# Ternary weights: magnitudes summed during the first attention, weights compared in halves, and rows normalised inside the second attention

**Profiler page.** One profiled execution on the slowest core, in us unless ns is written; L12 is line 12 of the kernel. 1 busy time (PEld: TensorE's weight loads), 2 busy tenths in 40 slices (PEclk: granted clock), 3 DMA queues, 4 the chain that ended last, 5 costly groups with the idle time before them and its releaser, 6 DMA issues. The chain is left out here.

```text
span 2817.0 us, 44361 instructions
## 1 busy us (share of the span) xinstructions
PE 2245.8 (80%) x15813; PEld 1186.7 (42%) x15813; DVE 1563.3 (55%) x2836; ACT 945.8 (34%) x1801; POOL 586.2 (21%) x475
## 2 busy tenths in 40 slices
PE   4788877399803897677774878999999999999994
PEld 1455554145501443344442654444444444444441
DVE  4566676478667776567774453444444544444423
ACT  2365556246723454255553232211111111111110
POOL 2021353311204200344442230111111111111102
PEclk9799988579956998878876988999999999999997
DMA  4332341533034200011112202010101011000001
GB/s 97 109 95 74 88 136 43 133 70 69 2 150 140 85 0 1 26 57 47 54 55 86 110 1 90 0 45 0 45 0 45 0 45 37 8 0 0 0 0 60
DMA packets 113822, 147.96 MB, mean 53 GB/s; under 512 B 28048, under 2 KB 79376, under 8 KB 112144
## 3 DMA queue, kind: packets, MB, share of 16 engines
q1 hardware_dynamic: 101392, 125.08, 14.5%
q10 hardware_dynamic: 9216, 12.59, 1.6%
q0 software_dynamic: 3072, 8.41, 0.8%
HBM read 110.66 MB, written 35.05 MB: 52 GB/s over the span
## 5 line engine op out<-in xcount | busy, mean ns | idle before, releaser
L1045 PE MATMUL bank<-xt,w 128*128 x3072 | 692.4, 386 | 42.9 <-POOL w L2645 38.0
L1045 PEld LDWEIGHTS bank<-xt,w 128*128 128x128 f16 x3072 | 305.2, 99 | 420.7 <-issue 70.5
L2571 DVE SCALAR_TENSOR_TENSOR inner<-bank,gelu 128x512 f32<-128x512 f32 x128 | 88.5, 691 | 596.4 <-PE bank L1045 596.4
L2508 PE MATMUL bank<-w,inner_part 128*128 128x512 f16 x1536 | 342.0, 379 | 0.0
L878 ACT ACTIVATE p_exp<-bank 128x512 f32<-128x512 f32 (+4 forms) x512 | 272.1, 532 | 205.4 <-PE bank L777 100.5
L939 DVE TENSOR_REDUCE top<-bank 128x1 f32<-128x512 f32 (+5 forms) x512 | 262.8, 543 | 110.0 <-PE bank L812 103.2
L2538 ACT ACTIVATE gelu<-bank 128x512 f32<-128x512 f32 x128 | 76.4, 597 | 693.2 <-PE bank L1045 693.0
L1009 POOL TENSOR_TENSOR p_lo<-p_exp,p_hi 128x512 f16<-128x512 f32 (+1 forms) x160 | 192.4, 1202 | 535.4 <-ACT p_hi L878 462.3
L2645 POOL TENSOR_TENSOR w<-code,s_lo 128x768 f16 x56 | 100.3, 1813 | 846.8 <-DVE w L2615 846.8
L878 ACT ACTIVATE p_hi<-bank 128x512 f16<-128x512 f32 (+4 forms) x512 | 274.7, 537 | 0.0
L2508 PEld LDWEIGHTS bank<-w,inner_part 128*128 128x128 f16 x1536 | 150.3, 98 | 181.2
(11 more groups left out here) (242 smaller groups left out, 3684.4 us busy)
## 6 DMA issues: line engine op xcount, KB each, us to landing
q_stack<-qk_parts_hi SPq DMA_DIRECT2D x64, 128.0 KB, 2.4
qk_parts_hi<-qk_part SPq DMA_DIRECT2D x48, 128.0 KB, 1.9
qk_parts_lo<-qk_part SPq DMA_DIRECT2D x48, 128.0 KB, 1.8
raw<-in_x_t SPq DMA_DIRECT2D x16, 256.0 KB, 4.7
k_stack<-qk_parts_hi SPq DMA_DIRECT2D x32, 128.0 KB, 3.1
q_stack<-qk_parts_lo SPq DMA_DIRECT2D x32, 128.0 KB, 2.7
x<-in_x SPq DMA_DIRECT2D x4, 1024.0 KB, 7.3
raw<-in_ctx ACTq DMA_DIRECT2D x16, 256.0 KB, 2.9
```

Of the source, the lines that this page charges most:

```text
L1045: last = nc.tensor.matmul(out, lhs(a, c), rhs(b, c), start=(c == 0 and n == 0), stop=(c == chunks - 1 and n == 2 and not more))
L2508: last = nc.tensor.matmul(core.psum[4 + t][:], part[p][n][:, t * P:(t + 1) * P], w[j][n % 2][q][:, (4 + n // 2) * GROUP:(5 + n // 2) * GROUP],
L2571: nc.vector.scalar_tensor_tensor(inner[n % 2][:], core.psum[2 * (n % 2) + 1][:], H_SCALE / W_SCALE, gelu[n % 2][:], ALU.mult, ALU.mult).th ...
```

**Timings so far.**

| what | number |
|---|---|
| median time | 2821.28 us |
| profiled execution, its own time and its span | 2818.83 us, 2817.0 us |
| busy in the span: PE, DVE, ACT | 80%, 55%, 34% |
| last row update of the second attention ends (DVE L1432) | 780.98 us |
| 16 row tiles scaled in the block behind it (DVE L583) | from 795.09 us, 7.39 us |
| summing magnitudes (ACT L1472), each matrix | 7.03 us |
| comparing (DVE L1494 and L1497), each matrix | 4.49 us and 8.75 us |
| second matrix in SBUF (ACT L1472 starts on it) | 825.92 us |
| third matrix asked for, in SBUF | 837.58 us, 851.46 us |
| first work of the feed-forward network (DVE L1761) | 873.51 us |

**Computes.**

```python
x = _layernorm(x + _L0_attn_ref(x, L0_attn_W_qkv, L0_attn_W_out), axis=-1)
x = _layernorm(x + _L0_xattn_ref(x, ctx_2048, ctx_2048, L0_xattn_gamma), axis=-1)
x = _layernorm(x + _L0_ffn_ref(x, L0_ffn_w_gate, L0_ffn_w_up, L0_ffn_w_down), axis=-1)
...
def _weight_quant(w):              # used for w_gate, w_up, w_down (each 512 x 2048 values)
    scale = jnp.clip(jnp.mean(jnp.abs(w)), EPS, None)
    wq = jnp.clip(jnp.round(w / scale), -1.0, 1.0) * scale
    return w + jax.lax.stop_gradient(wq - w)
```

**Change tried.** The sums of magnitudes are taken in the first attention: in each of 49 slots from step 1 on ScalarE takes the magnitudes of a 128 x 512 piece, with the sum as a by-product, and asks for the next piece into one of two buffers (48 pieces in all). The second attention normalises the rows of batches 0 to 2 in its slots of steps 3 to 5 (statistics in slots 2 and 3, the root in slot 4, scaling in slots 5 to 7) and is unrolled. The block that normalised all rows is gone; the last batch's four tiles are normalised in the block of the ternary weights, which now loads each matrix in halves into a ring of four and only compares.

```diff
@@ class RowNorm
-    def __init__(self, core, scope):
-        self.core = core
+    def __init__(self, core, scope, first=0):
+        self.core, self.first = core, first
...
     def take_stats(self, dve, t):
-        nc, k = self.core.nc, t % TB
-        stats, b = self.stats[:, 6 * k:6 * k + 6], t // TB
+        nc, k, n = self.core.nc, t % TB, t - self.first
+        stats, b = self.stats[:, 6 * k:6 * k + 6], n // TB
...
@@ Handover.scalar, run by ScalarE at the end of each slot of the first attention
         self.norm_scalar(act, step, h)
+        self.magnitudes.piece(act, Attention.HU * (step - 1) + h)
...
@@ cross_attention
+        norm = RowNorm(core, scope)
++        def scalar_slot(act, step, i, j):
+            if step >= 3 and (i, j) == (2, 0):
+                norm.take_root(act, step - 3)
+
+        def vector_slot(dve, step, i, j):
+            h, b = 2 * i + j, step - 3
+            if b < 0:
+                return
+            if i == 1:
+                for t in range(2 * j, 2 * j + 2):
+                    norm.take_stats(dve, b * TB + t)
+            for t in {5: (0,), 6: (1, 2), 7: (3,)}.get(h, ()):
+                norm.scale_row(dve, b * TB + t)
...
-                  dict(per_head=False, loads=6, parts=0, unrolled=False, sync=sync), dict(tensor=tensor, scalar=lambda act, u: None, vector=vector), scope,
-                  extra=dict(scalar=scalar_begin, gpsimd=gpsimd_begin, vector=vector_begin, tensor=tensor_begin, sync=sync_begin))
+                  dict(per_head=False, loads=6, parts=0, unrolled=True, sync=sync), dict(tensor=tensor, scalar=lambda act, u: None, vector=vector), scope,
+                  extra=dict(scalar=scalar_begin, gpsimd=gpsimd_begin, vector=vector_begin, tensor=tensor_begin, sync=sync_begin,
+                             scalar_slot=scalar_slot, vector_slot=vector_slot))
@@ new class, and ternary_weights rewritten
+class Magnitudes:
+
+
+
+
+    W, RAW = 512, 2
+
+    def __init__(self, core, ctx, matrices):
+        self.core, self.matrices = core, matrices
+        self.per = DC * matrices[0].shape[1] // self.W
+        self.sources = [w[c * P:(c + 1) * P, f:f + self.W] for w in matrices
+                        for c in range(w.shape[0] // P) for f in range(0, w.shape[1], self.W)]
+        self.sums = core.sbuf(ctx, "abs_sums", len(self.sources), F32)
+
+    def begin(self, scope):
+        core = self.core
+        self.raw = [core.sbuf(scope, "abs_raw", self.W, F32) for _ in range(self.RAW)]
+        self.loaded = [core.sem("abs_loaded") for _ in range(self.RAW)]
+        self.done = core.sem("abs_done")
+
+    def piece(self, act, slot):
+        nc, n = self.core.nc, slot - 1
+        if 0 <= n < len(self.sources):
+            raw = self.raw[n % self.RAW][:]
+            act.wait_ge(self.loaded[n % self.RAW], 16 * (n // self.RAW + 1))
+            nc.scalar.activation(raw, raw, ACT.Abs, accum_out=self.sums[:, n:n + 1]).then_inc(self.done, 1)
+        if 0 <= slot < len(self.sources):
+            if slot >= self.RAW:
+                act.wait_ge(self.done, slot - self.RAW + 1)
+            act.dma_start(self.raw[slot % self.RAW][:], self.sources[slot]).then_inc(self.loaded[slot % self.RAW], 16)
+
+
+def ternary_weights(core, scope, magnitudes, tiles, scale):
+
+
+    nc, matrices, count = core.nc, magnitudes.matrices, magnitudes.per * magnitudes.W * P
+    HALF = magnitudes.per * magnitudes.W // 2
     with ExitStack() as local:
-        raw = [core.xt[:].bitcast(F32), core.sbuf(local, "raw", cols, F32)]
-        ones = core.sbuf(local, "ones", P, F32)
-        sums = core.sbuf(local, "abs_sums", n_w, F32)
-        half = core.sbuf(local, "half_scale", 2 * n_w, F32)
-        loaded = [core.sem("w_loaded") for _ in range(2)]
-        ones_set, sum_done, total_done, scale_done, below_done, ternary_done = (
-            core.sem(n) for n in ("ones_set", "abs_sum_done", "total_done", "scale_done", "below_done", "ternary_done"))
+        xt, raw = core.xt[:].bitcast(F32), core.sbuf(local, "raw", 2 * HALF, F32)
+        ring = [tile[:, n * HALF:(n + 1) * HALF] for tile in (xt, raw) for n in range(2)]
+        ones, half = core.sbuf(local, "ones", P, F32), core.sbuf(local, "half_scale", 6, F32)
+        norm = RowNorm(core, local, NT - TB)
+        loaded = [core.sem("w_loaded") for _ in ring]
+        ones_set, total_done, sum_done, scale_done, below_done, ternary_done = (
+            core.sem(n) for n in ("ones_set", "total_done", "total_summed", "scale_done", "below_done", "ternary_done"))
         with nc.Block() as block:
             @block.sync
             def _(sp):
-                for n, (w, _, _) in enumerate(jobs):
-                    if n >= 2:
-                        sp.wait_ge(ternary_done, n - 1)
-                    sp.dma_start(raw[n % 2][:].rearrange("p (c n) -> p c n", c=w.shape[0] // P), features(w)
-                                 ).then_inc(loaded[n % 2], 16)
+                for n in range(2 * len(matrices)):
+                    src = features(matrices[n // 2])
+                    chunks = src.shape[1] // 2
+                    if n >= len(ring):
+                        sp.wait_ge(ternary_done, n - len(ring) + 1)
+                    sp.dma_start(ring[n % len(ring)].rearrange("p (c n) -> p c n", c=chunks),
+                                 src[:, n % 2 * chunks:(n % 2 + 1) * chunks, :]).then_inc(loaded[n % len(ring)], 16)
 
             @block.scalar
             def _(act):
-                for n, (_, ternary, _) in enumerate(jobs):
-                    act.wait_ge(loaded[n % 2], 16 * (n // 2 + 1))
-
-                    nc.scalar.activation(ternary, raw[n % 2][:], ACT.Abs, accum_out=sums[:, n:n + 1]).then_inc(sum_done, 1)
+                norm.take_root(act, 0)
 
             @block.tensor
             def _(pe):
                 pe.wait_ge(ones_set, 1)
-                for n in range(n_w):
-                    pe.wait_ge(sum_done, n + 1)
-                    nc.tensor.matmul(core.psum[n][:, 0:1], ones[:], sums[:, n:n + 1], start=True, stop=True
-                                     ).then_inc(total_done, 1)
+                nc.tensor.matmul(core.psum[0][:, 0:len(magnitudes.sources)], ones[:], magnitudes.sums[:], start=True, stop=True
+                                 ).then_inc(total_done, 1)
 
             @block.vector
             def _(dve):
+                def compare(n):
+                    m, r = n // 2, ring[n % len(ring)]
+                    part = tiles[m][:, n % 2 * HALF:(n % 2 + 1) * HALF]
+                    dve.wait_ge(loaded[n % len(ring)], 16 * (n // len(ring) + 1))
+                    nc.vector.tensor_scalar(part, r, half[:, 3 + m:4 + m], None, ALU.is_lt).then_inc(below_done, 1)
+                    dve.wait_ge(below_done, n + 1)
+                    nc.vector.scalar_tensor_tensor(part, r, half[:, m:m + 1], part, ALU.is_gt, ALU.subtract
+                                                   ).then_inc(ternary_done, 1)
+
                 nc.vector.memset(ones[:], 1.0).then_inc(ones_set, 1)
-                for n, (w, ternary, scale) in enumerate(jobs):
-                    dve.wait_ge(total_done, n + 1)
-                    nc.vector.tensor_scalar(scale, core.psum[n][:, 0:1], 1.0 / (cols * P), EPS, ALU.mult, ALU.max
-                                            ).then_inc(scale_done, 1)
-                    dve.wait_ge(scale_done, 3 * n + 1)
-                    for k, sign in enumerate((0.5, -0.5)):
-                        nc.vector.tensor_scalar(half[:, 2 * n + k:2 * n + k + 1], scale, sign, None, ALU.mult
-                                                ).then_inc(scale_done, 1)
-                    dve.wait_ge(scale_done, 3 * n + 3)
-                    nc.vector.tensor_scalar(ternary, raw[n % 2][:], half[:, 2 * n + 1:2 * n + 2], None, ALU.is_lt
-                                            ).then_inc(below_done, 1)
-                    dve.wait_ge(below_done, n + 1)
-                    nc.vector.scalar_tensor_tensor(ternary, raw[n % 2][:], half[:, 2 * n:2 * n + 1], ternary, ALU.is_gt,
-                                                   ALU.subtract).then_inc(ternary_done, 1)
-                dve.wait_ge(ternary_done, n_w)
+                for t in range(NT - TB, NT):
+                    norm.take_stats(dve, t)
+                dve.wait_ge(total_done, 1)
+                nc.vector.tensor_reduce(scale[:], core.psum[0][:, 0:len(magnitudes.sources)].rearrange("p (m n) -> p m n", n=magnitudes.per),
+                                        AX.X, ALU.add).then_inc(sum_done, 1)
+                dve.wait_ge(sum_done, 1)
+                nc.vector.tensor_scalar(scale[:], scale[:], 1.0 / count, EPS, ALU.mult, ALU.max).then_inc(scale_done, 1)
+                dve.wait_ge(scale_done, 1)
+                for k, sign in enumerate((0.5, -0.5)):
+                    nc.vector.tensor_scalar(half[:, 3 * k:3 * k + 3], scale[:], sign, None, ALU.mult).then_inc(scale_done, 1)
+                dve.wait_ge(scale_done, 3)
```

(48 more changed lines are left out.)

**Predicted.** The prediction took the 89 us stretch between second attention and feed-forward network as serial, so what leaves it leaves the end. Its terms: 2821 - 41 + 10 - 1 + 6 = 2795 us, range 2779 to 2813.

**After the run.** The edit saved 0.89% of the run time.

The kernel after took 2799.97 us (median of 8, 2792.74 to 2808.10) against 2826.98 us for the kernel before on the same chip (8 runs, 2813.56 to 2832.47). The ratio is 0.9911, with a 95% interval of 0.9893 to 0.9928: between 20 and 30 us faster, 25 us at the ratio and 27 us by the medians.

What follows compares the result with a forecast made beforehand.

Steps and rivals of the forecast that it cites:

- About 41 us gone: Between second attention and feed-forward network, where TensorE does nothing: serial stretch falls from 89 us to 47.5 to 48 us.
- The sum of comparisons: Ternary block: six halves of 2.25 and 4.4 us on VectorE, 39.8 us in all.
- the first half's arrival: Ternary block: the first half-matrix is there some 7.5 us after the block starts, while VectorE normalises the last batch.
- the comparisons to be faster than the loads that refill the buffers: Ternary block: six halves of comparisons, 39.8 us, run faster than the loads refill the ring.
- 10 us lost, less 1 us for the loop: Second attention: normalising three batches in the slots costs 10 us; unrolling the loop gives back 1 us.
- VectorE's added work: Second attention: four statistics and four scalings per batch, some 5.5 us on VectorE.
- The table loads: Second attention, ScalarE: per batch a root with a 1.28 us table load before and another back to the exponential.
- 6 us lost: First attention: 48 pieces, near 57 us of ScalarE work, mostly absorbed, with some waits; 6 us lost.
- late pieces: First attention: some waits for pieces that arrive late, part of the 6 us lost.
- The rival that each piece is paid in full: First attention: 1.2 us paid 48 times (57 us), beside 15 us in second attention: 2852 us; slower by over 1%: 0.05.
- The sum: Whole kernel: 2821 us less 41, plus 10, less 1, plus 6 gives 2795 us.

**Why the prediction held in sum and missed in the second attention.**

The forecast was 2795 us, 26 us below before; the kernel took 2799.97 us, 25 us below by the ratio of 0.9911 (0.9893 to 0.9928).

**The main cause of the gain: the magnitudes of the ternary weights no longer stand between the load of a matrix and its comparison.** Before, each matrix was loaded, summed by ScalarE in 7.03 us, and only then compared in 13.2 us by VectorE, which waited 19.9 us ahead of the first scale and 8.1 us ahead of the third. With the sums taken in the first attention, the block of the ternary weights lasts 49.4 us in place of 69.8. With whole matrices and early sums it lasted 54.0 us, so the early sums make 15.8 us and the halves 4.6. With the normalisation put back in its own block and the second attention in its loop, so that only this part of the change was left, the kernel was still faster than before, by a ratio of 0.9937 (0.9916 to 0.9958), 18 us.

**"About 41 us gone" between the second attention and the feed-forward network: right.** The stretch fell from 92.5 us (last row update to first load of the network) to 52.4, 40.1 us. The normalisation block and its barrier made 19.7 of it, the ternary block 20.4. The sum of comparisons held (40.8 us for six halves against 39.8 forecast), and so did the first half's arrival after 7.6 us (7.5 forecast), behind which the last batch's normalisation hides. The forecast also held the comparisons to be faster than the loads that refill the buffers; this did not hold, as VectorE waited for no load from the first half on.

**"10 us lost, less 1 us for the loop" in the second attention: the step that failed.** It lost 16.9 us net (246.4 to 263.3 us), and both terms were mis-sized. Normalising three batches in the slots cost 22.6 us (263.3 against 240.7 us with the normalisation in a block of its own and all else equal), and unrolling gave 5.7 us (240.7 against 246.4; 5.3 to 5.7 us up to the last step). TensorE's granted clock was lower with the normalisation in the slots, too (0.91, 0.91 and 0.82 in the three steps against 0.97, 0.96 and 0.91); what share of the 22.6 us is the clock's is not separated.

- VectorE's added work was sized right, 5.5 to 5.7 us a batch (forecast 5.5). Alone, with the root computed without a table load, it cost 11.3 us in three batches (252.0 us), close to the 10 us forecast for everything, 7.1 in the first of them, 3.7 in the second and 0.4 in the last, where VectorE takes no maxima.
- The table loads were named, but the 10 us left no room for them. A root costs ScalarE 2.92 us between two exponentials (1.28 to load, 0.30 for the root, 1.28 to load back). With a square root and its loads alone in the slots, the second attention took 7.7 us longer. On top of VectorE's work they cost 11.3 us. The Trainium skill ("ScalarE: Activation LUTs", What ACT_TABLE_LOAD costs) gives about 1283 ns for a load and 1380 ns more for a drain at every switch; the trace agrees on the load (1.28 us), while the drain does not show: the first load started 0.02 us after the last exponential had ended, and the next exponential 0.01 us after the load back.
- Unrolling was worth more than 1 us: in the loop TensorE's weight loads waited 20.0 us, in 131 us of that stage, on the issue of their own instructions, and unrolled 4.4 us in 127 us. Most of that turned into waits for VectorE's maxima (10.2 to 24.4 us), so the time fell by less.

So moving the normalisation brought nothing by itself: its own block cost 19.7 us, its place in the slots costs 22.6, and the kernel with the block put back took 2797.68 us (0.9923, 0.9898 to 0.9949), not to be told from the kernel after. In the three steps that took it up VectorE had been busy 42.3 of 48.8 us, 37.2 of 48.8 and 17.6 of 35.0: its added work cost more than its own length where it had been busy 87% of the time, and next to nothing where it had been busy half of it.

**"6 us lost" in the first attention: right.** The 48 pieces last 43 us added up and made ScalarE busy for 28 us more; without their loads and sums the second attention began 6.0 us earlier, and over all profiles some 7 us. Before, ScalarE had been busy 254 of 535 us up to there and had waited mostly on TensorE. The forecast laid part of the loss to late pieces; none shows, as ScalarE waited for no piece's load.

**The rival that each piece is paid in full (2852 us)** fell with the same measurement.

**The sum, 26 us forecast and 25 us timed: partly luck.** In the sum, the second attention's 8 us too little was not made up by another term: the profiled pair differs by 19.8 us. The timed difference of 25 us lies nearer to the forecast of 26 than the stages do, because the profiled execution of the kernel before was 8.2 us faster than its median. The kernel before varied by 19 us from run to run, so a hit within 1 us says nothing about the terms.

**What to carry to other kernels.**

A reduction that must end before the first use of its operand belongs where its engine is idle, even if the operand has to be loaded twice: here 12.6 MB more traffic and 28 us more of busy ScalarE cost about 7 us and freed 16. Before work is moved into the slots of a pipeline, sum the idle time there of the engine that gets it, in the very steps where it lands; here slots on an engine that had been busy 87, 76 and 50% of three steps, with two table loads in each, were no better than a block of 20 us that runs alone. A function from another table between exponentials costs two loads and the wait behind them, 2.6 us a time here, so fewer roots should be cheaper than one a batch (argued from that price, not run).

**What the runs showed of the hardware.**

The last step of the second attention has the same instructions in two kernels and took 34.9 us at a granted clock of 0.95 in one and 39.9 us at 0.79 in the other. The last 16 transposes show the two levels, 2.4 and 1.2 GHz: 1.94 us at a granted clock of 1.00 in the kernel before and 3.65 us at 0.50 with the normalisation back and the loop kept. TensorE was busy 27 to 31 us of the step in both, with pauses for row updates and exponentials; why the clock fell in one of them is not shown. A comparison of stages of a few us can hold 5 us of clock.

The kernel before, at the end of the second attention, in TensorE's timeline:

```profile
777.59 1.94 PE L1423 MATMUL bank<-ident,o 128*128 128x128 f32 x16 [0.82 <-DVE o L931]
```

The kernel with the normalisation back and the loop kept, at the same place:

```profile
784.85 3.65 PE L1439 MATMUL bank<-ident,o 128*128 128x128 f32 x16 [0.82 <-DVE o L934]
```

A row's scaling takes VectorE 0.54 us when nobody else is in its way (0.46 us each where 16 follow one another), and longer when GpSimd works at the same time. The timeline of the kernel after, in turn GpSimd's usual subtraction, one that overlaps with two instructions of VectorE, and the scaling beside it and alone:

```profile
673.06 1.16 POOL L1012 TENSOR_TENSOR p_lo<-p_exp,p_hi 128x512 f16<-128x512 f32 x1 [7.22 <-ACT p_hi L881]
...
676.01 1.76 DVE L922 TENSOR_TENSOR p_lo<-p_exp,p_hi 128x1536 f16<-128x1536 f32 x1 [2.05 <-ACT p_hi L881]
676.98 1.80 POOL L1012 TENSOR_TENSOR p_lo<-p_exp,p_hi 128x512 f16<-128x512 f32 x1 [2.76 <-ACT p_hi L881]
677.89 1.17 DVE L229 TENSOR_SCALAR x<-x,norm_mean_var,norm_rstd 128x512 f32<-128x512 f32 x1
...
691.61 0.54 DVE L229 TENSOR_SCALAR x<-x,norm_mean_var,norm_rstd 128x512 f32<-128x512 f32 x1
```

The scaling overlaps with GpSimd's subtraction for 0.89 us and is 0.63 us longer. The subtraction is 0.64 us longer, but not because of the scaling: it overlaps for 0.79 us with VectorE's own subtraction, which reads two tiles and keeps its 1.76 us. In the kernel with square roots alone in the slots, and no scaling, GpSimd's subtraction takes 1.80 us at the same overlap. And where the root was computed without a table load, a scaling that overlapped all of GpSimd's subtraction took 1.54 us, while GpSimd kept its 1.16 us:

```profile
679.15 1.54 DVE L229 TENSOR_SCALAR x<-x,norm_mean_var,norm_rstd 128x512 f32<-128x512 f32 x1
679.25 1.16 POOL L1012 TENSOR_TENSOR p_lo<-p_exp,p_hi 128x512 f16<-128x512 f32 x1 [3.78 <-ACT p_hi L881]
```

The Trainium skill ("GPSIMD Engine Reference", Specifications) says that GpSimd shares its SBUF interfaces with VectorE and that they contend when VectorE runs in a mode that uses two ports or has two inputs in SBUF. The trace agrees for the two inputs; in which mode the scaling ran it does not show.
